# In two of three state scans, ScalarE swaps the halves and VectorE multiplies once

## What was changed

In the second and third scan, ScalarE copies the state of the block before into `sx` with its halves swapped, in two operations of 64 partitions (`swap`), placed by hand in its order. VectorE then multiplies all 128 partitions of `sx` by the cross factor in place, where it had made two products of 64 partitions, and subtracts the product where it had added it: a step is four VectorE operations instead of five. The first scan stays as it was. Two pieces of weight work (`low_w`) move behind the last operation of their step, and `take_y(4, 0)` is followed by the last swap.

```diff
@@ -258,7 +259,17 @@
         SLOT = (None, None, 2, 3, 0, 1, 2, 3)
         UNIT_OF = (None, None, 0, 0, 1, 1, 2, 2)
         PB = (1, 1, 0, 2, 3, 4, 1, 0)
-        STEPS = 5 * (ND - 2)
+        SWAPPED = (False, True, True)
+        STEP_OPS = tuple(4 if s else 5 for s in SWAPPED)
+
+        def scan_base(k):
+            return sum(STEP_OPS[:k]) * (ND - 2)
+
+        def scan_done(g):
+            return scan_base(UNIT_OF[g] + 1)
+
+        def swaps(k, d):
+            return 2 * ((ND - 2) * sum(SWAPPED[:k]) + d)
 
         GEN = (2, 0, 3, 4, 5, 1, 6, 7)
         gen_at = {q: k for k, q in enumerate(GEN)}
@@ -501,7 +512,7 @@
                     pe.matmul(psU[:, c, :], toep[g % 2][:, c, :], x[:, g * G + c, :], start=(c % 2 == 0), stop=False)
 
             def last_states(g):
-                pe.wait_ge(scan_step, STEPS * (UNIT_OF[g] + 1))
+                pe.wait_ge(scan_step, scan_done(g))
                 for c in range(G):
                     mm = pe.matmul(psU[:, c, B:256], pows[PB[g]][:, c, 1:NJ],
                                    states(g)[:, c, :, :].rearrange("p d b -> p (d b)"), start=False, stop=(c % 2 == 1))
@@ -652,6 +663,17 @@
                     act.activation(states(q)[:, rows, :, :].rearrange("p c d b -> p c (d b)"),
                                    psU[:, rows, 0:(ND - 1) * B], ACT.Copy).then_inc(u_copied, 1)
 
+            def swap(k, d):
+
+                groups = UNITS[k]
+                n = G * len(groups)
+                s = st[:, SLOT[groups[0]] * G:SLOT[groups[0]] * G + n, d - 1, :]
+                if d == 1:
+                    act.wait_ge(u_copied, (groups[-1] - ND_DIR) * 2 + 2)
+                act.wait_ge(scan_step, scan_base(k) + 4 * (d - 1))
+                act.activation(sx[0:N, 0:n, :], s[N:P], ACT.Copy).then_inc(swapped, 1)
+                act.activation(sx[N:P, 0:n, :], s[0:N], ACT.Copy).then_inc(swapped, 1)
+
             def k_rows(q):
 
                 act.wait_ge(k_made, k_at[q] + 1)
@@ -746,33 +768,46 @@
             turns(7)
             take_y(0, 3)
             copy_u(5)
+            swap(1, 1)
             k_rows(5)
             k_rows(1)
             take_y(2, 0)
+            swap(1, 2)
             take_y(2, 1)
             sines(6)
             take_y(2, 2)
             take_y(2, 3)
             take_y(3, 0)
+            swap(1, 3)
             take_y(3, 1)
             take_y(3, 2)
             copy_v(6)
+            swap(1, 4)
             sines(7)
             take_y(3, 3)
             copy_u(6)
+            swap(1, 5)
             k_rows(6)
+            swap(1, 6)
             take_y(1, 0)
             copy_v(7)
             copy_u(7)
+            swap(2, 1)
             k_rows(7)
+            swap(2, 2)
             act.wait_ge(pows_ready, NG)
             act.wait_ge(v_made, 2 * (NG - ND_DIR))
             take_y(1, 1)
+            swap(2, 3)
             split_w(2)
             split_w(3)
             take_y(1, 2)
+            swap(2, 4)
+            swap(2, 5)
             take_y(1, 3)
-            for r in range(YQ):
+            take_y(4, 0)
+            swap(2, 6)
+            for r in range(1, YQ):
                 take_y(4, r)
             take_y(5, 0)
             take_y(5, 1)
@@ -909,7 +944,7 @@
 
 
                 groups = UNITS[k]
-                base, n = k * STEPS, G * len(groups)
+                base, n = scan_base(k), G * len(groups)
                 s = st[:, SLOT[groups[0]] * G:SLOT[groups[0]] * G + n, :, :]
                 heads = slice(groups[0] * G, groups[0] * G + n)
                 own = lam_own[:, heads].unsqueeze(2).to_broadcast([P, n, B])
@@ -928,6 +963,28 @@
                     beside(d, 0)
                     dve.wait_ge(scan_step, done + 4)
                     dve.tensor_tensor(s[:, :, d, :], s[:, :, d, :], sx[:, 0:n, :], ALU.add).then_inc(scan_step, 1)
+                    beside(d, 1)
+
+            def scan_swapped(k, beside):
+
+                groups = UNITS[k]
+                base, n = scan_base(k), G * len(groups)
+                s = st[:, SLOT[groups[0]] * G:SLOT[groups[0]] * G + n, :, :]
+                heads = slice(groups[0] * G, groups[0] * G + n)
+                own = lam_own[:, heads].unsqueeze(2).to_broadcast([P, n, B])
+                cross = lam_cross[:, heads].unsqueeze(2).to_broadcast([P, n, B])
+                dve.wait_ge(u_copied, (groups[-1] - ND_DIR) * 2 + 2)
+                for d in range(1, ND - 1):
+                    done = base + 4 * (d - 1)
+                    dve.wait_ge(scan_step, done)
+                    dve.tensor_tensor(sa[:, 0:n, :], s[:, :, d - 1, :], own, ALU.mult).then_inc(scan_step, 1)
+                    dve.wait_ge(scan_step, done + 1)
+                    dve.tensor_tensor(s[:, :, d, :], s[:, :, d, :], sa[:, 0:n, :], ALU.add).then_inc(scan_step, 1)
+                    beside(d, 0)
+                    dve.wait_ge(swapped, swaps(k, d))
+                    dve.tensor_tensor(sx[:, 0:n, :], sx[:, 0:n, :], cross, ALU.mult).then_inc(scan_step, 1)
+                    dve.wait_ge(scan_step, done + 3)
+                    dve.tensor_tensor(s[:, :, d, :], s[:, :, d, :], sx[:, 0:n, :], ALU.subtract).then_inc(scan_step, 1)
                     beside(d, 1)
 
             dt, ea, decay, theta, tanh, eq = (col(k) for k in range(6))
@@ -1105,14 +1162,14 @@
                 if (d, after) == (2, 0):
                     for g in range(4):
                         eye_w(g)
-                if (d, after) == (4, 0):
+                if (d, after) == (4, 1):
                     low_w(2)
-                if (d, after) == (5, 0):
+                if (d, after) == (5, 1):
                     low_w(3)
 
             scan(0, beside_a)
-            scan(1, beside_b)
-            scan(2, beside_c)
+            scan_swapped(1, beside_b)
+            scan_swapped(2, beside_c)
             dve.wait_ge(bias_step, 3)
             dve.tensor_tensor(b_stk[0][ones_rows, :], bias_hi, bias_in, ALU.add).then_inc(bias_ready, 1)
             eye_w(4)
```

More of the change, by code:

```diff
@@ L223, in conv_then_lora @@
         scan_step = sem("scan_step")
+        swapped = sem("swapped")
         u_copied = sem("u_copied")
```

## The computation

```python
# 1. a causal convolution over L = 1024 of 32 sequences x 64 heads, each head with its own kernel K
K = 2.0 * einsum('hn,hnl->hl', Ct, exp(dtA[:, :, None] * arange(L))).real   # 64 complex modes a head
y = irfft(rfft(x, 2 * L) * rfft(K, 2 * L), 2 * L)[..., :L] + x * D[:, None]
x = x + y * mask                                       # mask: position < length of the sequence
# 2. a linear layer with a low-rank adapter picked by sequence
x = x + (x @ W.T + b) + 2 * ((x @ A[slot]) @ Bm[slot])
```

## Baseline

| | |
|---|---|
| median of 3 runs | 342.23 us (342.21 to 342.51) |
| the profiled execution | 342.31 us, its span 340.5 us |
| granted TensorE clock | 1.0 |
| PE busy | 319.4 us, 94% of the span |
| DVE busy | 265.1 us, 78% |
| ACT busy | 130.8 us, 38% |
| chain that ended last | PE 79%, DVE 15%, ACT 2% |

### One profiled run, no edit

The page is one execution under the profiler, slowest core; times in us unless marked ns, Lnnn a source line. Parts: engine busy times, 40 slices in busy tenths (PEclk is TensorE's granted clock), DMA queues, the critical chain, the costliest instruction groups (busy, mean ns, idle before and its releaser), DMA issues.

```text
span 340.5 us, 5471 instructions
## 1 busy us (share of the span) xinstructions
PE 319.4 (94%) x1866; PEld 269.2 (79%) x1866; DVE 265.1 (78%) x439; ACT 130.8 (38%) x237; POOL 4.6 (1%) x18
## 2 busy tenths in 40 slices
PE   0698999999999989789999999999999999999996
PEld 0586999999999979668878788787788788788784
DVE  6998799799999987789579489399399399398440
ACT  5989758955333367212311311211211231132011
POOL 0400000000000000000000000000000000000000
PEclk9999999999999999999999999999999999999999
DMA  7901996049826544034233223232333323323011
GB/s 233 418 20 21 346 301 206 0 124 404 280 82 229 171 147 117 0 94 154 77 108 123 82 103 123 92 122 93 100 121 113 114 91 108 123 88 119 10 62 62
DMA packets 23595, 45.81 MB, mean 135 GB/s; under 512 B 2764, under 2 KB 13468, under 8 KB 22174
## 3 DMA queue, kind: packets, MB, share of 16 engines
q1 hardware_dynamic: 23362, 45.37, 39.7%
q10 hardware_dynamic: 220, 0.28, 0.2%
HBM read 37.15 MB, written 8.50 MB: 134 GB/s over the span
## 4 chain that ended last, share of the span: by engine, by line
PE 79%; DVE 15%; ACT 2%; issue 2%; DMA 1%; DVEq 0%; ACTq 0%
PE psU L606 18%; PE psU L597 17%; PE psU L592 16%; PE psY L490 7%; PE psU L447 5%; PE psY L520 3%; PE psV L433 3%; PE psY L525 3%; PE psY L579 2%; PE psU L610 2%; DVE st L927 1%; DVE sx L925 1%; DVE sa L922 1%; DVE sx L924 1%; DVE st L930 1%
## 5 line engine op out<-in xcount | busy, mean ns | idle before, releaser
L812 ACT ACTIVATE res<-psU 128x512 f32<-128x512 f32 x32 | 19.2, 599 | 136.1 <-PE psU L610 136.1
L606 PE MATMUL psU<-w_lo,xs_hi 128*128 128x512 f32 x256 | 64.9, 395 | 0.0
L597 PE MATMUL psU<-w_hi,xs_lo 128*128 128x512 f32 x256 | 64.4, 398 | 0.0
L592 PE MATMUL psU<-w_hi,xs_hi 128*128 128x512 f32 x256 | 62.4, 395 | 2.0 <-ACT xs_hi L830 2.0
L592 PEld LDWEIGHTS psU<-w_hi,xs_hi 128*128 128x128 f32 x256 | 47.9, 187 | 14.0 <-issue 2.3
L606 PEld LDWEIGHTS psU<-w_lo,xs_hi 128*128 128x128 f32 x256 | 48.1, 188 | 11.7
L597 PEld LDWEIGHTS psU<-w_hi,xs_lo 128*128 128x128 f32 x256 | 47.3, 187 | 12.6 <-issue 1.6
L490 PEld LDWEIGHTS psY<-x,window 128*128 128x128 f32 x256 | 36.4, 191 | 1.6 <-issue 0.8
L490 PE MATMUL psY<-x,window 128*128 128x256 f32 (+7 forms) x256 | 37.7, 307 | 0.0
L1174 DVE COPY h_sum<-psY 32x128 f32<-32x128 f32 x16 | 4.5, 279 | 38.2 <-PE psY L579 38.0
L1143 DVE TENSOR_TENSOR zt<-x,mask 128x1024 f32 (+1 forms) x15 | 30.0, 2003 | 0.5
(11 more groups left out here) (140 smaller groups left out, 377.6 us busy)
## 6 DMA issues: line engine op xcount, KB each, us to landing
x<-xT SPq DMA_DIRECT2D x8, 1024.0 KB, 9.5
window<-kdir SPq DMA_DIRECT2D x16, 512.0 KB, 5.6
xt<-xB SPq DMA_DIRECT2D x16, 512.0 KB, 3.3
out<-res SPq DMA_DIRECT2D x32, 256.0 KB, 2.0
toep<-kpad SPq DMA_DIRECT2D x6, 512.0 KB, 8.3
w_raw<-wT SPq DMA_DIRECT2D x1, 2048.0 KB, 16.0
w_raw<-wT SPq DMA_DIRECT2D x2, 1024.0 KB, 4.7
a_raw<-loraA SPq DMA_DIRECT2D x32, 64.0 KB, 1.8
```

The lines of the kernel that those rows point to most:

```text
L592: pe.matmul(acc[:, cols], xs_hi[u][:, c, :], w_hi[:, c, cols], start=(c == 0), stop=False)
L597: pe.matmul(acc[:, cols], xs_lo[u][:, c, :], w_hi[:, c, cols], start=False, stop=False)
L606: pe.matmul(acc[:, cols], xs_hi[u][:, c, :], w_lo[:, c, cols], start=False, stop=False)
L812: act.activation(res[u][:, 512 * half:512 * half + 512], psU[:, 4 * u + 2 * half:4 * u + 2 * half + 2, :].rearrange("p a f -> p (a f)"), A ...
```

## Expected

TensorE was taken to set the pace up to the linear layer, with one 1.3 us gap. 1.3 us gained and 0.7 lost gave 0.5 to 0.6 us faster, 341.7 us, range 340.8 to 343.0.

## Measured

New time over old: 1.0035, so close to no change.

| | before | changed |
|---|---|---|
| median | 342.48 us (342.21 to 342.57, 7 runs) | 343.43 us (343.26 to 344.62, 7 runs) |
| ratio, 95% interval | | 1.0035 (1.0022 to 1.0047) |
| span of the profiled execution | 340.5 us | 341.1 us |
| its time | 342.31 us | 343.27 us |

The last two rows hold a first hint: the span grew by 0.6 us and the time by 0.96. Part of the loss lies where the profile has no instructions.

The account below looks back on a forecast made before the run.

Parts of the forecast that it names:

- TensorE stands still in one place only, for 1.3 us: From 66 us to the linear layer's end: one gap, at a ScalarE take behind a weight split; closing it gains 1.3 us.
- the scans cost no more than this gap: Second and third scan: VectorE saves 4.3 us a scan, but the scan itself costs no more than the 1.3 us gap.
- the time which VectorE saves in the second scan buys nothing: Second scan would end near 92 us, but the third starts at 96.34 when ScalarE has copied the last injected states.
- the third scan ends near 118 us: Third scan: about 3 us saved are left after one late swap, so the weight split no longer waits.
- the swaps cost TensorE 0.4 us at the first take behind them: Second scan: first swap at 67.24 us pushes a take to 70.7, while TensorE wants the bank at 70.40: 0.4 us stall.
- 0.3 us at the take behind the last one: Last swap pushes a take in a stretch with 1.02 us of idle time between takes: about 0.3 us more.
- the forecast's own two times, 70.7 and 70.40 us: First swap: 70.7 is the delayed end of the take, 70.40 when TensorE wants the bank; the stall was put at 0.4 us.
- the strongest way to the other side: Swaps waiting for VectorE hold up copies of v and y another 1 to 2 us: 343.2 us; no chance of its own.

Follow-up runs that it names:

- bias row early: The kernel before the change, with the VectorE operation that makes the bias row moved between the first and second scan, no swaps: 341.07 us, ratio 0.9961.
- small copies: The kernel before the change plus 24 ScalarE copies of one element, in three lots of eight where ScalarE stands idle: 342.42 us, ratio 0.9989.

## Review

### Why the prediction was wrong

The forecast was 341.7 us, 0.5 to 0.6 us faster than before; the changed kernel took 343.43 us, 0.95 us slower. The main cause of the loss is the place of the swaps in ScalarE's order. ScalarE copies ("takes") each result of y out of one of two banks that TensorE fills in turn, and some pairs of swap copies stood ahead of takes that TensorE was waiting for. That cost TensorE 1.14 us in the second scan and 0.83 us in the third, against 1.52 us that the shorter third scan gave back. With the same twelve swaps and only three of them moved behind takes (VectorE filling its first wait with work of its own) the kernel took 341.67 us, where the changed kernel took 343.65 and the one before 342.49. The second cause, 0.35 us, lies outside the span of the profile and follows the number of VectorE's operations.

1. The forecast said that TensorE stands still in one place only, for 1.3 us, and that the scans cost no more than this gap. For the gap that the change can close this was right. It left out the wait of 2.0 us ahead of the linear layer, which is the same before and after. The gap near 123 us was a weight split of ScalarE that waited for the bias row made after the third scan. With that one operation moved ahead and no swap at all the kernel took 341.07 us, 1.4 us less than before, though the third scan ended no earlier, at 121.0 us against 120.9. The term was set at 1.3 us; it is 1.52 us with TensorE's restart.

2. The forecast said that the time which VectorE saves in the second scan buys nothing, and that the third scan ends near 118 us. Both were right. The second scan ended at 92.9 us instead of 96.2, and VectorE then stood idle for 4.73 us; the third ended at 118.5. With swaps in the second scan alone the kernel took 343.94 us, 1.45 us more than before.

3. The forecast said that the swaps cost TensorE 0.4 us at the first take behind them and 0.3 us at the take behind the last one. This term failed: the two places were right (0.85 and 0.56 us with their restarts), two more were missed (0.30 and 0.27 us), and together it was 1.97 us, not 0.7. Already the forecast's own two times, 70.7 and 70.40 us, give 0.3 and not 0.4. Three things were missing. A pair of swaps takes 1.30 us (two starts 0.65 apart), not 1.1: I had halved the 1.06 us of an operation of 1024 columns, but half the columns took 0.63, so about 0.2 us of it do not shrink (1.06 less 0.63 is 0.43 for 512 columns). The first copy behind a pair no longer overlapped with the end of the one ahead, 0.14 us, so the first wait was 0.74 us. And I followed one take for each suspected place, not all behind it: the second swap, at 71.24 us, ran straight behind the late take and pushed the next one to 72.55 (0.20 us), the fifth swap of the third scan pushed a take to 112.2 (0.17 us), the last cost 0.45. Each of the four also cost 0.10 or 0.11 us of restart.

The Trainium skill, Perfetto Trace Analysis, DVE / Act Engine Instruction, says that on this chip the next instruction of ScalarE or VectorE may prefetch its data only once the one before has finished executing, a fixed cost for each instruction. The trace agrees that a part of each copy is fixed, by the 0.2 us above; it does not show what that part is. The number of partitions does not shorten a copy either: 64 partitions by 512 columns take 0.63 us, and a take of 128 partitions by 512 takes 0.60. The Trainium skill, ScalarE: Activation LUTs, Rules for kernel authors, gives about 0.3 us an ACTIVATE whose bias is a pointer operand, and about 0.83 ns an element; an estimate from it is 0.73 us for 512 columns. The swaps, plain copies without such an operand, took 0.63.

4. The forecast named as the strongest way to the other side that swaps which wait for VectorE hold up later copies (of v and of y) by 1 to 2 us, and gave 343.2 us for it. The time came out near that, but this was less than half of the road, so the nearness of the two numbers is luck. The copies of v before the last injection were on time. The fifth and the last swap of the third scan did wait for VectorE (1.49 and 1.21 us) and then held takes, 0.83 us with restarts; the other 1.14 us came from the first two swaps of the second scan, which were ready at once and simply stood in front.

5. Not foreseen at all: with any of the swaps in, the time exceeded the span by 2.2 us instead of 1.8. A semaphore more or 24 ScalarE instructions more, added to the kernel before, left it at 1.8. Twelve tiny memsets, added to the changed kernel so that VectorE had its 439 operations again, brought it down to 1.8 (342.87 us with them). So it follows how many operations VectorE has. One instruction packet fewer goes with it. The Trainium skill, Runtime: NRT & Kernel Launch, Instruction fetch mechanics, says that an engine's instructions are fetched in blocks of 256, ahead of their use. The rows would fit a program end that moved across the border of a block, but no run here shows that it did, or what the engine does in the 0.35 us.

The sum, as the runs have it: 1.14 + 0.83 - 1.52 = 0.45 us in the stretch of the scans and 0.35 outside the span make 0.8 of the 0.95 us. TensorE came to the stretch 0.14 us later in the profiled execution; among the other kernels this offset lay between 0.1 us earlier and 0.41 later, and it stays unexplained.

### What to carry to other kernels

Work handed to an engine with much idle time can cost more by its place in that engine's order than by its amount; here the same twelve pairs of copies cost TensorE 1.97 us in one order and 0.3 us in another. List every operation queued behind each insertion with the time at which someone needs it, and follow the delay until it has died out, not only to the first victim. Before shortening a long chain, look at what really waits for its end. Here a 1.2 us operation that had no need to stand behind the scan was all of it, and moving it gained 1.5 us of TensorE's time, as much as the shorter scan and without its costs. Where differences are below 1 us, compare time less span as well: here twelve operations of VectorE more or less moved it by 0.35 us.

### What the runs showed of the hardware that was not expected

- A wait of TensorE costs more than the idle time printed. The three waits with 0.29, 0.57 and 1.25 us printed cost 0.56, 0.85 and 1.5 us from start to start; 0.10 or 0.11 us of that is the first product behind the wait, 0.70 us long instead of 0.59. Two shorter waits, 0.17 and 0.20 us, print no idle time at all. Start to start is the safer measure.
- In three of the kernels (bias row early, third scan only, small copies) the granted clock of the profiled execution fell from 2.4 to 1.2 GHz in the first tile of the linear layer, in others not, though TensorE had stood idle for 2.0 us ahead of it in all. TensorE with swaps in the third scan only (length of the window, busy time, granted clock, DMA share, GB/s):

```profile
140.00:141.00 1.00, 1.00 (x4) 0.50 0.00 0
141.00:142.00 1.00, 1.00 (x4) 0.50 0.00 0
142.00:143.00 1.00, 1.00 (x4) 0.50 0.00 0
```

  Its first 16 matmuls took 5.54 us, where the changed kernel needed 3.99. Little of that reached the end of the tile: TensorE waits 1.3 us for x later in this tile anyway, and from the tile's start to the end of that wait it was 7.33 us instead of 7.18. These three profiled executions have a mean granted clock of 0.995. In the kernel before, the 28 of 68 executions beside the experiments with that mean took 342.65 to 343.59 us (median 343.02), and the other 40 had a median of 342.3. In the kernel with the bias row early and in the one with three swaps later, those at 0.995 were not slower than the others. No profile of the kernel before at 0.995 was taken, so what makes its 0.7 us stays open.
